# Expert stage of a decoder: each fp32 product done as three products of float32r parts

## The reference, cut to the stage that changes

The kernel computes a two-layer decoder: a gated recurrence, cross-attention with pruning, a mixture of eight experts, a linear attention with decay, a second cross-attention and a second mixture. The change acts in the first mixture of experts, in what follows the routing. `buf` holds 8 experts x 1024 slots of 256 numbers; H is 256 and F is 512.

## Time and profile before

| what | value |
|---|---|
| median of 3 runs | 1912.87 us (1912.59 to 1916.29) |
| span of the profiled execution | 1911.3 us |
| mean granted TensorE clock, share of full speed | 0.982 |
| TensorE busy, whole span | 1762.1 us (92%) |
| VectorE, ScalarE, GpSimd busy, whole span | 1259.9, 990.1, 641.4 us |
| stretch 985 to 1345 us (the expert stage): TensorE busy | 354.81 us of 360.00 |
| stretch 1030 to 1300 us: TensorE, VectorE, ScalarE, GpSimd busy | 270.00, 60.99, 47.37, 12.07 us of 270.00, clock 1.00 |

### The profile page before, as it was taken

The page is one execution under the profiler, slowest core; times in us unless marked ns, Lnnn a source line. Parts: engine busy times, 40 slices in busy tenths (PEclk is TensorE's granted clock), DMA queues, the critical chain, the costliest instruction groups (busy, mean ns, idle before and its releaser), DMA issues. The chain is left out here.

```text
span 1911.3 us, 26133 instructions
## 1 busy us (share of the span) xinstructions
PE 1762.1 (92%) x8373; PEld 1045.1 (55%) x8373; DVE 1259.9 (66%) x2937; ACT 990.1 (52%) x2600; POOL 641.4 (34%) x821
## 2 busy tenths in 40 slices
PE   7999978899998988989889999999769999999997
PEld 5565544455454554555446555666455666566553
DVE  2686589889999999998411211322467888886665
ACT  4335689999999999996231111112332333233220
POOL 2000065555767666676400001000543223312100
PEclk9999989999999999999899999999889999999999
DMA  6248841122223222223653344331421201200000
GB/s 221 75 171 276 263 119 56 51 67 67 81 66 97 65 75 91 61 83 134 205 172 110 120 141 146 110 110 55 154 83 39 72 23 50 50 15 14 11 12 22
DMA packets 164071, 183.29 MB, mean 96 GB/s; under 512 B 19652, under 2 KB 143803, under 8 KB 162912
## 3 DMA queue, kind: packets, MB, share of 16 engines
q1 hardware_dynamic: 157792, 165.46, 27.2%
q0 software_dynamic: 6144, 16.18, 2.8%
HBM read 119.01 MB, written 63.18 MB: 95 GB/s over the span
## 5 line engine op out<-in xcount | busy, mean ns | idle before, releaser
L926 POOL TENSOR_SCALAR xa_probs<-xa_probs,xa_small 128x512 f32<-128x512 f32 x512 | 345.6, 691 | 213.1 <-DVE xa_small L1090 213.1
L999 ACT ACTIVATE xa_probs<-xa_ps_s,xa_small 128x512 f32<-128x512 f32 x512 | 364.2, 754 | 15.7 <-DVE xa_small L1096 14.6
L1096 DVE TENSOR_REDUCE xa_small<-xa_ps_s 128x2 f32<-128x1024 f32 x256 | 309.2, 1209 | 20.3 <-PE xa_ps_s L1376 19.8
L1389 PE MATMUL xa_ps_t<-xa_ident,xa_probs 128*128 128x128 f32 x2048 | 301.9, 281 | 11.8 <-ACT early L758 4.9
L1389 PEld LDWEIGHTS xa_ps_t<-xa_ident,xa_probs 128*128 128x128 f32 x2048 | 227.3, 141 | 142.0 <-ACT early L758 45.3
L2702 PE MATMUL ta_ps_e<-late,ta_x5T 128*128 128x512 f32 x512 | 235.8, 594 | 1.4 <-DVE ta_acc L2425 1.4
L1376 PE MATMUL xa_ps_s<-xa_k,xa_q 96*128 96x512 bf16 x496 | 149.8, 383 | 44.7 <-ACT xa_probs L999 44.4
L1681 ACT ACTIVATE ex_hid<-ex_ps_g 128x512 f32<-128x512 f32 x64 | 38.2, 597 | 254.3 <-PE ex_ps_u L1882 254.3
L1781 DVE TENSOR_TENSOR ex_hid<-ex_hid,ex_ps_u 128x512 f32<-128x512 f32 x64 | 44.0, 688 | 188.7 <-ACT ex_hid L1681 188.7
L2425 DVE SCALAR_TENSOR_TENSOR ta_acc<-ta_ps_e,ta_gate,ta_acc 128x256 f32<-128x256 f32 x256 | 123.6, 483 | 67.3 <-PE ta_ps_e L2702 60.8
L2702 PEld LDWEIGHTS ta_ps_e<-late,ta_x5T 128*128 128x128 f32 x512 | 93.9, 189 | 96.8 <-issue 83.3
(11 more groups left out here) (414 smaller groups left out, 3038.1 us busy)
## 6 DMA issues: line engine op xcount, KB each, us to landing
scratch_qk_parts<-front_w_all SPq DMA_DIRECT2D x16, 768.0 KB, 5.7
xa_q<-scratch_qk_parts SPq DMA_DIRECT2D x186, 64.0 KB
xa_k<-scratch_qk_parts SPq DMA_DIRECT2D x186, 64.0 KB
scratch_buf<-late SPq DMA_DIRECT2D x8, 1024.0 KB, 5.3
early<-in_L_ffn_Wg SPq DMA_DIRECT2D x16, 512.0 KB, 5.9
early<-in_L_ffn_Wu SPq DMA_DIRECT2D x16, 512.0 KB, 6.2
early<-in_L_ffn_Wd SPq DMA_DIRECT2D x16, 512.0 KB, 6.8
ex_xs<-scratch_buf SPq DMA_DIRECT2D x16, 512.0 KB, 5.4
```

The costliest lines, as they stand in the source:

```text
L926: ins = pool.tensor_scalar(probs[n % NP][:, t, :], probs[n % NP][:, t, :], rinv[n % 2][:, t:t + 1], 1.0, ALU.mult, ALU.mult)
L999: ins = act.activation(probs[n % NP][:, t, :], ps_s[j][:, t % 2, :], ACT.Exp, bias=nmax[n % 2][:, t:t + 1], accum_out=rsum[n % 2][:, t:t + 1])
L1096: dve.tensor_reduce(nmax[n % 2][:, 2 * j:2 * j + 2], ps_s[j][:, :, :], AX.X, ALU.max, negate=True).then_inc(max_up, 1)
L1389: ins = pe.transpose(ps_t[t % 2][:, i * P:(i + 1) * P], probs[m % NP][:, i, t * P:(t + 1) * P], ident[:, :])
```

```diff
+        gh, gl, uh, ul = ([r.sb(f"{n}{u}", [P, DH, F], F32R) for u in range(2)] for n in ("gh", "gl", "uh", "ul"))
+        xh, xl = ([r.sb(f"{n}{u}", [P, DH, S], F32R) for u in range(2)] for n in ("xh", "xl"))
+        dhl = r.sb("dhl", [P, FT, 2, D], F32R)
+        z, fb = (r.sb(n, [P, T, D]) for n in ("z", "fb"))
+        hh, hl = (r.sb(n, [P, FT, S], F32R) for n in ("hh", "hl"))
+        hid = [r.sb(f"hid{u}", [P, S]) for u in range(2)]
         xs = [r.sb(f"xs{j}", [P, T, D]) for j in range(3)]
-        xsT, out = ([r.sb(f"{n}{u}", s) for u in range(2)] for n, s in (("xsT", [P, DH, S]), ("out", [P, T, D])))
-        hid = [r.sb(f"hid{u}", [P, FT, S]) for u in range(2)]
-        wg, wu, wd, nw = k.wg, k.wu, k.wd, k.nw
-        x2, fb, z = (r.sb(n, [P, T, D]) for n in ("x2", "fb", "z"))
+        x2 = r.sb("x2", [P, T, D])
+        wg, wu, wd, nw, out = k.wg, k.wu, k.wd, k.nw, k.out
...
-        ps_d = r.ps("ps_d", [P, T, D])
+        ps_d = r.ps("ps_d", [P, 2, 2, D])
+        ps_c = ps_d[:, :, :, :].rearrange("p t i n -> p (t i) n")
...
+        def projection(m, i):
+
+            raw, high, low = ((wg, gh, gl), (wu, uh, ul))[i // DH]
+            return [of[m % 2][:, i % DH, :] for of in (raw, high, low)]
+
+        def descent(m, i):
+
+            part = slice(2 * i, 2 * i + 2)
+            return wd[m % 2][:, part, :], dhl[:, part, 0, :], dhl[:, part, 1, :]
...
+                if m + 2 < NU:
+                    sp.wait_ge(dl_up, 2 * m + 2)
+                    sp.wait_ge(gul_up, 2 * DH * (m + 1))
+                    sp.wait_ge(xl_up, DH * (m + 1))
+                    k.load_expert(sp, a, m + 2, w_ld[m % 2])
+                sp.wait_ge(out_up, T * (m + 1))
...
+            def low_projection(m, i):
+                raw, high, low = projection(m, i)
+                pool.wait_ge(guh_up, 2 * DH * m + i + 1)
+                pool.tensor_tensor(low, raw, high.bitcast(F32), ALU.subtract).then_inc(gul_up, 1)
+
+            def low_descent(m, i):
+                raw, high, low = descent(m, i)
+                pool.wait_ge(dh_up, 2 * m + i + 1)
+                pool.tensor_tensor(low, raw, high.bitcast(F32), ALU.subtract).then_inc(dl_up, 1)
...
+            for m in range(NU):
+                for j in range(FT):
+                    if m + 1 < NU and j < FT - 1:
+                        low_projection(m + 1, j)
+                    if j < 2:
+                        low_descent(m, j)
+                    elif j == 2 and m + 1 < NU:
+                        low_projection(m + 1, 3)
...
-                    ins = act.activation(xsT[u][:, h, :], ps_t[:, h, :], ACT.Copy, scale=nw[u][:, h:h + 1])
-                ins.then_inc(xsT_up, 1)
+                    act.activation(xh[u][:, h, :], ps_t[:, h, :], ACT.Copy, scale=nw[u][:, h:h + 1]).then_inc(xh_up, 1)
+
+            def high_projection(m, i):
+                raw, high, _ = projection(m, i)
+                wait(act, w_ld[m % 2], 64 * (m // 2) - 16 * (m == NU - 1))
+                wait(act, gu_up, FT * (m - 1))
+                act.activation(high, raw, ACT.Copy).then_inc(guh_up, 1)
+
+            def high_descent(m, i):
+                raw, high, _ = descent(m, i)
+                wait(act, d_up, T * m)
+                act.activation(high, raw, ACT.Copy).then_inc(dh_up, 1)
+
+            def high_hidden(m, j):
+                n = FT * m + j
+                act.wait_ge(hid_up, n + 1)
+                wait(act, d_up, T * m)
+                act.activation(hh[:, j, :], hid[n % 2][:, :], ACT.Copy).then_inc(hh_up, 1)
...
-                    act.wait_ge(gu_up, FT * m + j + 1)
-                    act.activation(hid[m % 2][:, j, :], ps_g[j % 2][:, :], ACT.Gelu).then_inc(gelu_up, 1)
+                    n = FT * m + j
+                    act.wait_ge(gu_up, n + 1)
+                    wait(act, hl_up, n - 1)
+                    act.activation(hid[n % 2][:, :], ps_g[j % 2][:, :], ACT.Gelu).then_inc(gelu_up, 1)
+                    if m + 1 < NU and j < FT - 1:
+                        high_projection(m + 1, j)
+                    high_hidden(m, j)
+                    if j < 2:
+                        high_descent(m, j)
+                    elif j == 2 and m + 1 < NU:
+                        high_projection(m + 1, 3)
...
+            def low_rows(m):
+                for h in range(DH):
+                    dve.wait_ge(xh_up, DH * m + h + 1)
+                    dve.scalar_tensor_tensor(xl[m % 2][:, h, :], ps_t[:, h, :], nw[m % 2][:, h:h + 1], xh[m % 2][:, h, :].bitcast(F32),
+                                             ALU.mult, ALU.subtract).then_inc(xl_up, 1)
...
-                    dve.wait_ge(gelu_up, FT * m + j + 1)
-                    dve.tensor_tensor(hid[m % 2][:, j, :], hid[m % 2][:, j, :], ps_u[j % 2][:, :], ALU.mult).then_inc(hid_up, 1)
+                    n = FT * m + j
+                    dve.wait_ge(gelu_up, n + 1)
+                    dve.tensor_tensor(hid[n % 2][:, :], hid[n % 2][:, :], ps_u[j % 2][:, :], ALU.mult).then_inc(hid_up, 1)
+                    dve.wait_ge(hh_up, n + 1)
+                    dve.tensor_tensor(hl[:, j, :], hid[n % 2][:, :], hh[:, j, :].bitcast(F32), ALU.subtract).then_inc(hl_up, 1)
...
+                if m < NU - 2:
+                    low_rows(m + 1)
+                for t in range(T):
+                    if (m, t) == (NU - 1, 2):
                         back()
-                dve.wait_ge(d_up, m + 1)
-                wait(dve, st[m % 2], 16 * (m // 2))
-                dve.tensor_copy(out[m % 2][:, :, :], ps_d[:, :, :]).then_inc(out_up, 1)
...
+            def down(m, t, js):
+                if js[0] == 0:
+                    wait(pe, out_up, T * m + t - 1)
+                for j in js:
+                    pe.wait_ge(hl_up, FT * m + j + 1)
+                    if j % 2 == 0:
+                        pe.wait_ge(dl_up, 2 * m + j // 2 + 1)
+                    pe.matmul(ps_d[:, t % 2, :, :].rearrange("p i n -> p (i n)"), hh[:, j, t * P:(t + 1) * P],
+                              dhl[:, j, :, :].rearrange("p i n -> p (i n)"), start=(j == 0), stop=False)
+                    ins = pe.matmul(ps_d[:, t % 2, 1, :], hl[:, j, t * P:(t + 1) * P], dhl[:, j, 0, :], start=False, stop=(j == FT - 1))
+                if js[-1] == FT - 1:
+                    ins.then_inc(d_up, 1)
...
-                wait(pe, w_ld[u], 64 * (m // 2) - 16 * (m == NU - 1))
-                pe.wait_ge(xsT_up, m + 1)
+                pe.wait_ge(gul_up, 2 * DH * (m + 1))
+                pe.wait_ge(xl_up, DH * (m + 1))
                 for j in range(FT):
                     wait(pe, hid_up, FT * m + j - 1)
-                    for wt, ps in ((wg[u], ps_g[j % 2]), (wu[u], ps_u[j % 2])):
+                    cols = slice(j * P, (j + 1) * P)
+                    for wh, wl, ps in ((gh[u], gl[u], ps_g[j % 2]), (uh[u], ul[u], ps_u[j % 2])):
                         for h in range(DH):
-                            ins = pe.matmul(ps[:, :], wt[:, h, j * P:(j + 1) * P], xsT[u][:, h, :], start=(h == 0), stop=(h == DH - 1))
+                            pe.matmul(ps[:, :], wh[:, h, cols], xh[u][:, h, :], start=(h == 0), stop=False)
+                            pe.matmul(ps[:, :], wh[:, h, cols], xl[u][:, h, :], start=False, stop=False)
+                            ins = pe.matmul(ps[:, :], wl[:, h, cols], xh[u][:, h, :], start=False, stop=(h == DH - 1))
...
-                pe.wait_ge(hid_up, FT * m + FT - 1)
-                wait(pe, out_up, m)
-                for t in range(T):
-                    if (m, t) == (NU - 2, 2):
-                        m_scores()
-                    for j in range(FT):
-                        if (t, j) == (0, FT - 1):
-                            pe.wait_ge(hid_up, FT * m + FT)
-                        ins = pe.matmul(ps_d[:, t, :], hid[u][:, j, t * P:(t + 1) * P], wd[u][:, j, :], start=(j == 0), stop=(j == FT - 1))
-                ins.then_inc(d_up, 1)
+                for part in (range(FT - 1), range(FT - 1, FT)):
+                    for t in range(2):
+                        down(m, t, part)
+                if m == NU - 2:
+                    m_scores()
+                for t in range(2, T):
+                    down(m, t, range(FT))
```

More of the change, by code:

```diff
@@ L8 @@
 BF16 = mybir.dt.bfloat16
+F32R = mybir.dt.float32r
 U8 = mybir.dt.uint8
@@ L608, in __init__ @@
         self.v_bias, self.bo = sb([P, D]), sb([P, D])
+        self.nw = [ctx.enter_context(nc.sbuf_tensor(f"nw{u}", [P, DH], F32)) for u in range(2)]
         self.ew, self.eb = sb([P, DH, E, D]), sb([E, D])
@@ L630, in experts @@
         self.wg, self.wu = ([sb([P, DH, F]) for _ in range(2)] for _ in range(2))
-        self.wd, self.nw = [sb([P, F // P, D]) for _ in range(2)], [sb([P, DH]) for _ in range(2)]
+        self.wd, self.out = ([sb([P, n, D]) for _ in range(2)] for n in (F // P, T))
     def load_expert(self, sp, a, m, done):
@@ L642, in load_norm, with stage_attend_route @@
         sp.dma_start(self.nw[m % 2][:, :], a["L0_ffn_norm_wP"][m % E]).then_inc(done, 16)
```

(97 more changed lines are left out.)

## The result

The kernel got slightly faster: 1903.2 us (median of 9 runs) against 1916.3 us for the kernel before beside it, a ratio of 0.9933 with a 95% interval of 0.9913 to 0.9953. That is about 13 us where 55 were forecast, and it lies outside the range. In the two profiled executions the expert stage itself, from the start of its first gate product to that of its last down product, went from 354.6 us (985.87 to 1340.42) to 339.0 (989.80 to 1328.85), 15.5 us less. The spans differ by only 8.2 us because the stretches around the stage took 7.3 us longer in this execution. Of these, 0.9 us is the change's own: from the first transposes of unit 0 to the first gate product it takes 4.22 us instead of 3.36.

The account below looks back on a forecast made before the run. TensorE bounds the expert stage: a unit falls from 21.52 to 16.3 us, saving 83 us in 16 units; 26 us of waits and 2 at start and end leave 55. Forecast 1858 us, 8 chances in 10 for 1834 to 1886.

Parts of the forecast that it names:

- The direction: Whole kernel: faster, chance 0.88, because a float32r product takes one pass where an fp32 product takes four.
- VectorE and GpSimd work at the same time at no cost to each other: Expert stage: VectorE, ScalarE and GpSimd do roughly 10, 10 and 7 us in a unit, which fits under TensorE.
- the price of the products: Unit on TensorE: 48 instructions of 0.215 us (10.3 us) and 16 down pairs of 0.215 + 0.108 (5.2 us).
- The clock: TensorE in the expert stage: clock 1.00 before the change; products priced at the full 2.4 GHz.
- One pass for a float32r product: Expert products: one pass of about 0.215 us for 512 columns; the rival, two passes, gives 2078 us (slower: 0.10).
- The wait for the third down block: End of each unit: VectorE makes low rows before taking the first down block; TensorE waits 1.6 us a unit, 26 us.
- 2 us for the start and the end: Start of the expert stage and its last two units, whose chains are less covered: 2 us more lost.

## Why the prediction was wrong

The direction was right, and for the reason given: a float32r product takes about half the time of one fp32 instruction, and an fp32 product takes two of these. The size was not: the kernel got 13 us faster (ratio 0.9933, 0.9913 to 0.9953) instead of 55. The expert stage took 354.6 us before and 339.0 after; 55 us less would be 299.5. Two steps of the forecast failed. It let VectorE and GpSimd work at the same time at no cost to each other; with nearly all of GpSimd's part taken away, 20.2 us of the stage came back. And it put the price of the products too low, which is some 22 us by the rows, of which 8 came back because it put a wait too high.

**The main cause.** The forecast added up VectorE's and GpSimd's work in a unit, some 10 and 7 us, and let both fit under TensorE, each at its own price. They do not run side by side freely. While a GpSimd subtract of two SBUF operands runs, VectorE's subtracts, multiplies and combine steps with all their operands in SBUF stand still: a multiply of one column took 1.25 us instead of 0.15 and ended with the GpSimd instruction beside it, and the subtract for the low part of the hidden values took 0.99 us in the mean instead of 0.69. GpSimd is held in its turn: its subtracts that began while such a VectorE subtract still had 0.45 to 0.59 us to run took 1.61 to 1.74 us instead of 1.29. With GpSimd's subtracts cut to one column from the third unit on, and all else unchanged, the kernel took 1880.2 us (ratio 0.9801, 0.9771 to 0.9830): 20.2 us of the stage came back. With the same subtracts done whole by VectorE instead, which is some 66 us more work for it, the kernel took 1888.4 us (ratio 0.9843, 0.9815 to 0.9871), again less than the changed kernel; so the amount of work on VectorE is not the main cause. Nor are GpSimd's results late: its six subtracts took 8.8 us in a unit of 18.8, and no wait of TensorE in the stage ended with one. The Trainium skill states the rule in "SBUF — State Buffer", section "SBUF: two separate sides": GpSimd shares a pair of ports with those VectorE instructions that have two SBUF inputs or run in a two-port mode; it is an exclusive lock, held for the whole instruction, and the other one fully blocks. The trace agrees, down to two ends 0.02 us apart.

**Why it strikes in some units and not in others.** Units are counted from 0. In units 5 to 9 the subtracts for the low part of the hidden values are held too, but inside the 10.95 us of gate and up products, which hide it: these units took 18.8 us, and 18.7 with GpSimd at one column. In units 1 to 4 VectorE also builds a table of decays for the next stage, and in units 10 to 13 it combines and normalises the first rows, by short steps on SBUF, and each of them can wait for a whole GpSimd subtract. They stand between the hidden values and the products that wait for them; units of 20 to 25 us were the result. The forecast judged the average unit and overlooked that these steps, costless while TensorE was the limit, stand in the queue that now sets the pace. Unit 0 has another cause: its 20.4 us, and its 23.3 before the change, go with a lower clock at the start of the stage (0.92 and 0.93 granted). In the run in which GpSimd subtracts one column and VectorE takes the first two down blocks before the low rows, the clock was 1.00 there and unit 0 took 18.3 us, although GpSimd's subtracts in it were still whole.

**The clock.** The forecast let TensorE stay at full clock. In the changed kernel the granted clock was 1.00 in a quiet unit, 0.92 in unit 2 and 0.93 in unit 10, in which TensorE had idled several times before it fell to the lower of its levels (1.2 instead of 2.4 GHz). TensorE was busy for 19.7 and 19.8 us in these two units and for 17.9 in a quiet one with the same products, so the fall costs about 1.8 us in each, an estimate from these rows. With GpSimd at one column and VectorE taking the first two down blocks earlier, the clock stayed at 1.00 from unit 1 to 13. So the loss of clock goes with the waits; it is part of their price here, and no run changed it alone.

**One pass for a float32r product** was right. But its price was taken as half of a fp32 instruction, 0.215 us, where the starts lie 0.227 apart, and the pair of down products takes 0.37 us in the mean ((7.08 - 1.11) / 16), not 0.323. That is 1.4 us a unit, some 22 us in all. The forecast had found 0.215 again as the difference of two durations, 383 ns for a bf16 product and 592 for a fp32 instruction, but these differ by 209. The trace of before had a figure nearer by: two bf16 products of 512 columns in a row, 0.383 us each in the mean, last 0.60 us together, so the second starts some 0.22 later. The Trainium skill gives about 216 ns as the gap of an isolated product of 512 columns at full clock, and about 131 ns for a sustained stream in which each product has its own weight load ("TensorE: Matmul & The Clock Gate", section "Back-to-back issue gap"). The trace shows neither figure: the products here, each with its own weight load, start 227 ns apart at granted clock 1.00.

**The wait for the third down block** was seen in kind: VectorE makes the low rows of the next unit before it takes the first down block, and TensorE waits for the room. It was put at 1.6 us a unit and is 1.1 in the quiet ones. With the first two blocks taken before the low rows the kernel took 1889.7 us (ratio 0.9847, 0.9821 to 0.9873), and the quiet unit fell from 18.82 to 18.27 us. Together with GpSimd at one column it took 1869.6 us (ratio 0.9758, 0.9717 to 0.9799), and the stage 304.5 us.

**The sum.** The stage took 39.5 us more than forecast. A quiet unit of 18.82 us instead of the 18.0 forecast is 14 us in 16 units: the 22 for the price less the 8 for the wait. The nine long units lie 30 us over the quiet one, but 2.6 of that was there before the change, in units 0 and 13, and the forecast had set aside 2 us for the start and the end. 14 + 30 - 2.6 - 2 is 39.4. What is left of the long units once both waits are gone, some 1.6 us at most in each of units 10 to 13, was not taken further. Nor was VectorE's own wait: in each of the 64 hidden groups it stands idle for 0.70 us until ScalarE has rounded the group, 44.7 us in all, and what another order would gain is not shown.

## What to carry to other kernels

Before work is moved to GpSimd, look at what VectorE does in the same stretch. In this kernel its two-input and scaling steps on SBUF alone waited for GpSimd's subtracts, and GpSimd's for them, and the short ones lost most for their size. Sum the engines' work unit by unit, with the side work that only some units carry, rather than for the average unit. And take the price of a product from the distance between starts in the trace, in a stream of the same kind.

## What the runs showed that was not expected

The VectorE instruction with an operand in PSUM that meets GpSimd's subtracts most often is not held by them. The multiply of the hidden values reads the up product from PSUM and lies beside GpSimd subtracts in most groups, yet its longest duration is 0.689 us. Its neighbour in the queue, the subtract for the hidden low, whose operands are all in SBUF, ranges from 0.69 to 2.34 us in the same trace (minimum, median and maximum, in ns):

```profile
L1869 DVE TENSOR_TENSOR ex_hid<-ex_hid,ex_ps_u x64: 661/687/689, 995.1 to 1321.7; 128x512 f32<-128x512 f32 x64
...
L1871 DVE TENSOR_TENSOR ex_hl<-ex_hid,ex_hh x64: 691/1015/2336, 996.4 to 1323.1; 128x512 fp32r<-128x512 f32 x64
```

Nor is every VectorE instruction on SBUF alone held. In unit 12 VectorE takes the statistics of four blocks of rows, with one input and the output in SBUF, beside a GpSimd subtract. They take 0.40 to 0.41 us each, as they do with GpSimd at one column (0.41):

```profile
1246.79 1.39 DVE L1797 BATCH_NORM_STATS2 ex_st<-ex_z 128x6 f32<-128x256 f32 x4
```

```profile
1246.27 1.76 POOL L1657 TENSOR_TENSOR ex_dhl<-early,ex_dhl 128x512 fp32r<-128x512 f32 x1
```

A scaling step, which also has one input in SBUF, was held: `ex_z<-ex_x,route_s` took 0.34 us alone and up to 1.38 beside a GpSimd subtract.
